# Another order for GpSimd's queue of scatters, weight loads and gathers in a kernel of routed trees

**Trace summary.** The page is one execution under the profiler, slowest core; times in us unless marked ns, Lnnn a source line. Parts: engine busy times, 40 slices in busy tenths (PEclk is TensorE's granted clock), DMA queues, the critical chain, the costliest instruction groups (busy, mean ns, idle before and its releaser), DMA issues.

```text
span 668.6 us, 14895 instructions
## 1 busy us (share of the span) xinstructions
PE 537.2 (80%) x4430; PEld 444.9 (67%) x4430; DVE 403.8 (60%) x1254; ACT 272.1 (41%) x684; POOL 358.6 (54%) x435
## 2 busy tenths in 40 slices
PE   0667999999879996978999997999995822877760
PEld 0335667777658995968899995878874512766650
DVE  6979399999725663645666672566678310665640
ACT  1253466556423442433455545565670300322210
POOL 7160014456777785277714004777557772476772
PEclk9997999999997998988999997999997765999975
DMA  8992124447614669597656542122107435544400
GB/s 267 404 358 76 37 58 108 114 115 231 223 53 144 187 190 337 164 291 240 187 159 175 143 148 91 54 84 84 41 1 268 131 106 140 133 138 123 131 10 0
DMA packets 98904, 99.34 MB, mean 149 GB/s; under 512 B 10101, under 2 KB 83346, under 8 KB 98048
## 3 DMA queue, kind: packets, MB, share of 16 engines
q1 hardware_dynamic: 51696, 46.96, 22.7%
q0 software_dynamic: 13648, 30.32, 14.4%
q10 hardware_dynamic: 33504, 21.27, 12.1%
HBM read 49.85 MB, written 48.58 MB: 147 GB/s over the span
## 4 chain that ended last, share of the span: by engine, by line
PE 64%; DMA 9%; DVE 8%; issue 7%; POOL 5%; ACT 3%; DVEq 0%; SPq 0%; ACTq 0%; POOLq 0%
PE psum L1415 10%; PE psum L1448 9%; DMA rows<-slots 7%; PE psum L1304 5%; PE psum L1500 4%; PE psum L1397 4%; PE psum L1520 4%; POOL slots_f L523 4%; PE psum L1313 3%; PE psum L1430 3%; PE psum L1414 2%; PE psum L1447 2%; DVE arena L323 2%; PE psum L1287 2%; PE psum L1507 2%
## 5 line engine op out<-in xcount | busy, mean ns | idle before, releaser
L463 POOL DMA_INDIRECT slots<-token_rows,dest x96 | 96.5, 1005 | 100.5 <-DVE dest L725 72.5
L1415 PE MATMUL psum<-arena,leaf_place 128*128 x504 | 118.3, 320 | 0.0
L1448 PE MATMUL psum<-arena,leaf_place 128*128 x504 | 115.3, 313 | 0.1
L1397 PE MATMUL psum<-eye,rows 128*128 128x128 f32 x252 | 70.8, 288 | 36.0 <-DMA rows<-slots_f 21.3
L467 POOL DMA_INDIRECT sort_then_gather<-sorted_out,dest x64 | 61.2, 956 | 70.4 <-DMA sorted_out<-leaf_place 47.1
L1415 PEld LDWEIGHTS psum<-arena,leaf_place 128*128 128x128 f32 x504 | 81.0, 202 | 3.7
L530 POOL DMA_INDIRECT out<-leaf_place,arena x63 | 61.6, 979 | 39.0 <-DVE leaf_place L826 21.6
L1448 PEld LDWEIGHTS psum<-arena,leaf_place 128*128 128x128 f32 x504 | 79.7, 199 | 4.1 <-issue 0.2
L323 DVE TENSOR_TENSOR arena<-arena 128x480 f32<-128x480 f32 (+14 forms) x210 | 72.4, 422 | 4.7 <-ACT arena L995 4.6
L1447 PE MATMUL psum<-arena,leafT 72*128 x252 | 57.0, 226 | 20.7 <-issue 17.2
L1069 ACT ACTIVATE leaf_place<-psum 128x384 f32<-128x384 f32 x84 | 41.2, 490 | 78.0 <-PE psum L1430 77.6
(11 more groups left out here) (219 smaller groups left out, 1178.2 us busy)
## 6 DMA issues: line engine op xcount, KB each, us to landing
slots<-arena SPq DMA_DIRECT2D x3, 4032.0 KB, 24.9
rows<-slots SPq DMA_DIRECT2D x63, 192.0 KB
sorted_out<-leaf_place ACTq DMA_DIRECT2D x63, 192.0 KB
slots_f<-unused_row ACTq DMA_DIRECT2D x6, 1349.2 KB
arena<-in_w SPq DMA_DIRECT2D x2, 2176.0 KB, 10.4
arena<-in_w POOLq DMA_DIRECT2D x16, 272.0 KB, 7.0
arena<-in_w SPq DMA_DIRECT2D x2, 2048.0 KB, 12.3
arena<-in_w POOLq DMA_DIRECT2D x16, 256.0 KB, 7.3
```

Source lines behind the costliest of these rows:

```text
L463: pool.indirect_dma_start(slots[r], bass.IndirectOffsetOnAxis(ap=dest[:, t, r:r + 1], axis=0), xn_all[:, t, :], None).then_inc(scattered[r ...
L1397: last = T.transpose(bank(b)[:, t * P:(t + 1) * P], rows[b][:, t, :], eye[:, :])
L1415: last = T.matmul(to, rowsT[b][:, t * P:(t + 1) * P], w1_v[:, bass.ds(g * COLS, COLS)], start=False, stop=True)
L1448: last = T.matmul(to, hidT[b][:, t * P:(t + 1) * P], w2_v[:, bass.ds(g * D, D)], start=False, stop=True)
```

**Timings so far.**

| | before |
|---|---|
| median of 3 runs | 671.32 us |
| lowest, highest | 669.72, 672.97 us |
| profiled execution, its own time | 670.27 us |
| profiled execution, span | 668.6 us |
| PE busy | 537.2 us, 80% of the span |
| POOL (GpSimd) busy | 358.6 us, 54% |
| DVE busy | 403.8 us, 60% |
| ACT busy | 272.1 us, 41% |
| mean granted TensorE clock | 0.916 of full speed |

**Task.**

```python
def _fff(x, nw, nb, w1, b1, w2, b2, act):
    node = zeros
    for _ in range(8):
        logit = einsum('bsd,bsd->bs', x, nw[node]) + nb[node]
        node = 2 * node + 1 + (logit > 0)
    leaf = node - 255
    h = act(einsum('bsd,bsdl->bsl', x, w1[leaf]) + b1[leaf])     # 128 -> 16
    return einsum('bsl,bsld->bsd', h, w2[leaf]) + b2[leaf]       # 16 -> 128

xn = layernorm(x)
q, k, v = _fff(xn, q_...), _fff(xn, k_...), _fff(xn, v_...)      # relu
y = xn + softmax(q @ k.T / sqrt(128)) @ v
ffn = y + _fff(y, f_...)                                         # gelu
out = x + taylor_attention(xn) + ffn
```

**Patch.** Only the order of GpSimd's queue changes, and what it waits for between the pieces. The scatters of q and k now alternate: the 8 tiles of two batches for q, then the same 8 tiles for k. Eight of v's scatters follow. After the wait for the Taylor attention, k's weights are issued in eight pieces (a transfer of w1 and one of w2 each) with three scatters of v behind each piece, and each piece but the first waits until one more trio of an even number has been stored. v's weights are issued in eight pieces as well, with three gathers of q behind each and no wait between them; the last eight gathers of q follow. The number and size of all transfers stay as they were.

```diff
--- before.py
+++ after.py
@@ -456,33 +456,48 @@
             pool.wait_ge(s["bias_stored"], 16 * PARTS)
             load_biases(pool, 0)
             pool.wait_ge(s["zeroed"], 16 * QKV)
-            for r in range(QKV):
-                for t in range(TILES):
-                    if r == 0 and t % TPB == 0:
-                        pool.wait_ge(s["dest_ready"], t // TPB + 1)
-                    pool.indirect_dma_start(slots[r], bass.IndirectOffsetOnAxis(ap=dest[:, t, r:r + 1], axis=0),
-                                            xn_all[:, t, :], None).then_inc(scattered[r], 16)
+
+            def scatter(r, t):
+                pool.indirect_dma_start(slots[r], bass.IndirectOffsetOnAxis(ap=dest[:, t, r:r + 1], axis=0), xn_all[:, t, :],
+                                        None).then_inc(scattered[r], 16)
+
+            for n in range(0, BATCH, 2):
+                for r in range(2):
+                    for t in range(n * TPB, (n + 2) * TPB):
+                        if r == 0 and t % TPB == 0:
+                            pool.wait_ge(s["dest_ready"], t // TPB + 1)
+                        scatter(r, t)
 
             def gather(to, tile, r, at, done):
                 pool.indirect_dma_start(to, None, sorted_out[r], bass.IndirectOffsetOnAxis(ap=at[:, tile, r % QKV:r % QKV + 1],
                                                                                            axis=0)).then_inc(done, 16)
 
-            def load_weights(r):
-
+            def load_piece(r, n):
                 w1_v, w2_v, _, _ = weights(r)
-                load_biases(pool, r)
-                with pool.Fori(0, W_PIECES) as it:
-                    for to, src in ((w1_v, w1[r]), (w2_v, w2[r])):
-                        cols = src.shape[1] // W_PIECES
-                        pool.dma_start(to[:, bass.ds(it * cols, cols)], src[:, bass.ds(it * cols, cols)]).then_inc(w_in[r], 16)
-
+                for to, src in ((w1_v, w1[r]), (w2_v, w2[r])):
+                    cols = src.shape[1] // W_PIECES
+                    pool.dma_start(to[:, n * cols:(n + 1) * cols], src[:, n * cols:(n + 1) * cols]).then_inc(w_in[r], 16)
+
+            BESIDE = 3
+            for t in range(TILES - BESIDE * W_PIECES):
+                scatter(2, t)
             pool.wait_ge(s["t_added"], EARLY)
-            load_weights(1)
+            load_biases(pool, 1)
+            for n in range(W_PIECES):
+                if n:
+                    pool.wait_ge(two["stored"][0], 16 * n)
+                load_piece(1, n)
+                for t in range(TILES - BESIDE * (W_PIECES - n), TILES - BESIDE * (W_PIECES - n - 1)):
+                    scatter(2, t)
 
             for c in range(2):
                 pool.wait_ge(two["stored"][c], 16 * used(1, c))
-            load_weights(2)
-            for t in range(TILES):
+            load_biases(pool, 2)
+            for n in range(W_PIECES):
+                load_piece(2, n)
+                for t in range(BESIDE * n, BESIDE * (n + 1)):
+                    gather(q_all[:, t, :], t, 0, dest, s["q_in"])
+            for t in range(BESIDE * W_PIECES, TILES):
                 gather(q_all[:, t, :], t, 0, dest, s["q_in"])
```

**Forecast.** The prediction took TensorE to bound the q, k and v trees, stalled in two stretches by bursts of weights. Of 9.7 + 10.6 = 20.3 us lost it counted 18 as gained: 671.3 - 18 = 653 us, range 648 to 664.

**Outcome.** Faster: a run takes 1.0% less time than it did.

| | before | after |
|---|---|---|
| median | 670.96 us (4 runs) | 662.18 us (4 runs) |
| lowest, highest | 669.72, 672.97 us | 660.33, 665.29 us |
| span of the profiled execution | 668.6 us | 658.6 us |
| ratio, 95% interval | | 0.9898 [0.9859, 0.9938] |

The account below looks back on a forecast made before the run.

Parts of the forecast that it names:

- What bounds the trees, and the size of the loss: q, k, v trees: TensorE binds; two stretches lack 88 and 96 matmuls, 9.7 and 10.6 us, together 20.3 us.
- That all of this loss comes from the weights: Loads of rows of 9.29 and 10.45 us are caused by k's and v's weights, 4 MB each issued in one go.
- That k's pieces give nearly all of theirs back: k's 4 MB, spread over some 40 us, stop the stall; for k and v together 18 of 20.3 us are gained.
- That the move of k's weights into the start of q's tree costs nothing: No cost counted there; k's eighth pair waits for a store near 249 us, needed near 265 us: early enough.
- That v's pieces give back nearly all of theirs: v's stretch, 285 to 315 us, loses 10.6 us; for k and v together 18 of 20.3 us are gained.
- That v's last piece is in time: It is issued near 316 us, lands near 320, and v's tree asks near 325 us: a small margin.
- The feared opposite: Each of 16 pieces still delays a load of rows on TensorE's path by 1.2 us; 19 us return, about 672 us.

**Why the prediction had the sign right and the size wrong.**

**The main cause.** The change is faster because 4 MB of weights no longer enter the DMA engines in one go in front of the rows that TensorE's next trio needs. A trio is three tiles of rows, one load of SyncE; the 63 trios of q, k and v are counted from 0, and an undisturbed one takes 2.8 us. For k the cause is read from the traces: trios 13 to 23 took 37.53 us with the sixteen transfers issued in one go, 29.01 us with pieces, and 28.35 to 30.03 us in the four other traces that had k's weights in pieces; no kernel put k's weights back. For v it is shown by undoing it: with v's weights put back in one go (and the gathers of q behind them, as before the change) a load of rows of 10.00 us returned, the clock fell to 0.83 in the 30 us around it, and the kernel took 0.9939 [0.9906, 0.9971] of the time before instead of 0.9898 [0.9859, 0.9938]. That is 0.4% for v's part, the two intervals overlapping. Against the kernel with v's pieces held to k's stores, on the same chip and with ten executions each, it is 0.7%: 0.9939 against 0.9870 [0.9829, 0.9910], medians of 662.98 and 658.16 us, the intervals touching at their ends.

**What bounds the trees, and the size of the loss: right.** The forecast counted 88 and 96 matmuls missing in the two stretches with bursts, 9.7 and 10.6 us. By ScalarE's activations the losses were 37.53 - 28 = 9.5 us in trios 13 to 23, and 51.45 - 39.2 = 12.3 us in trios 23 to 37.

**That all of this loss comes from the weights: wrong in part.** The forecast counted the biases (twelve small transfers, 6.1 us of issue ahead of each tree's weights) only as time of GpSimd. In the kernel before, k's biases leave by themselves, the weights from 251.62 us on, and the chain of waits has a late load beside them:

```profile
245.43 4.69 POOL L293 DMA_DIRECT2D arena<-bias_parts  x9
250.11 1.52 POOL L296 DMA_DIRECT2D arena<-bias_parts  x3
```

```profile
247.00 5.68 DMA rows<-slots
```

Trio 16 came 4.39 us behind trio 15, where it took 3.01 us in the kernel after. Beside v's biases the same is seen in the kernel after and in the three with another order of v's part: a load of 4.59 to 5.39 us in the chain, over by the time that the first weights are issued or 0.1 us behind it, and trio 25 coming 3.2 to 4.0 us behind trio 24 instead of 2.8. In the two other traces, the kernel before among them, trio 25 wasn't late beside v's biases. The change cuts up the weights and leaves the biases in one go, so this part of the loss, up to 1.4 us for a tree, was not to be had by it.

**That k's pieces give nearly all of theirs back: right within their own stretch.** It gave 8.5 us. About 1.4 us of them are the loss beside the biases, which left this stretch for the start of q's tree.

**That the move of k's weights into the start of q's tree costs nothing: the step that failed.** The forecast moved k's transfers from 245 us to the start of q's tree and had no term for what they cost there; it only asked whether the pieces come in time. The biases and the first piece now leave at 201.75 to 209.1 us, when q's tree wants its third and fourth trio of rows. Those two loads stand in the chain of waits with 4.16 and 5.94 us, and trios 0 to 13 took 40.40 us instead of 37.69; in three other kernels, with the same code up to there and only v's part changed, on another chip, they took 41.88, 42.36 and 43.82 us. So the start costs 2.7 us, and up to 6.1 us in those, on the path that sets the end. The stretch view shows it. First two stretches of before:

```profile
205.00:210.00 5.00, 5.00 (x33) 4.55 (x32) 3.11 (x14) 1.50 (x5) 3.78 (x5) 0.68 0.30 93
210.00:215.00 5.00, 5.00 (x47) 4.88 (x46) 3.43 (x12) 2.41 (x7) 3.78 (x5) 1.00 0.56 170
```

and the same two after:

```profile
205.00:210.00 5.00, 4.45 (x21) 3.59 (x21) 2.37 (x12) 0.74 (x3) 4.70 (x9) 0.50 0.77 131
210.00:215.00 5.00, 3.38 (x27) 3.10 (x27) 2.82 (x9) 1.74 (x5) 2.36 (x3) 0.95 0.98 216
```

48 matmuls instead of 80. TensorE also stayed longer at its lower clock: granted 0.50 of full speed (1.2 GHz) from 205 to 210 us, where it had risen to 0.68 on average before. That isn't the cause: in the three other kernels with the same code there the clock was 1.00 in this stretch, and their start lost more. Issuing the same transfers later, once a trio is stored, didn't remove the cost: a load of rows of 7.83 us appeared behind them, the trios 0 to 13 took 44.02 us, and the ratio was 0.9893 [0.9813, 0.9973], as without the delay. So the cost goes with the block of biases and first piece, not with the moment at which q's tree begins; this rests on one trace.

**That v's pieces give back nearly all of theirs: mis-sized.** With 18 of 20.3 us counted as gained, some 9 us were meant for each tree; trios 23 to 37 gained 5.35 us and kept a loss of 46.10 - 39.2 = 6.9 us. About 3.4 us of this loss fall in trios 24 to 27 (11.80 us for three trios), beside the biases and the first pieces. The rest seems to go with the pace: the pieces for k wait for stores and come 5.7 to 9.4 us apart, v's have no wait: a piece and three gathers every 5.0 us, at a DMA share of 0.96, with loads of rows of 5.0 to 5.5 us in the chain behind the first piece. With v's pieces also held to k's stores the trios 23 to 37 took 44.37 us, and with the gathers moved behind them 42.20 us; in that last one trios 27 to 35, beside pieces and nothing else of GpSimd's, ran at 2.82 us each, and about 1.9 of the 3.0 us still lost stand in trios 24 to 27. That is one execution each. The ratios, 0.9870 [0.9829, 0.9910] and 0.9877 [0.9792, 0.9962], lie on the faster side of 0.9898, but don't tell these kernels from the change or from each other. The trace of the kernel with k's biases and pieces later, with v's code as in the change, had 52.17 us in this part, in an execution of 670.02 us: such loads of rows fall differently from one execution to the next.

**That v's last piece is in time: right.** The forecast had the last store of q near 271 us and the last piece near 316 us. The store came at 277.0 us, since less was gained ahead of it, the rounds took 5.0 us instead of 5.3, and the last piece was issued at 318.2 us; no wait for weights shows in TensorE's waits.

**The start of trio 0, 2.3 us later, isn't shown to be the change's.** With the same code up to there three kernels, on another chip, had it at 205.7 to 206.3 us, earlier than the 207.55 us before; with the biases held back it came at 207.51 us, no earlier. So of the 9 us that the forecast had too much, about 2.7 stand at the start of q's tree, 3.7 in v's part, 0.5 in k's own stretch and 2.3 in this start, whose cause stays open.

**The feared opposite,** every piece delaying rows until the gain was gone, was half true: 16 pieces each at 1.2 us were feared. What came was 2.7 us at the start and 6.9 us left in v's part.

**What stays open.** How the loss at the start divides between the twelve transfers of biases and the first 0.5 MB of weights behind them, since no kernel parted them. Each alone costs less than the two together: biases alone up to 1.4 us, as above, and a piece with the scatters behind it 0 to 1.7 us in k's part of the five traces with pieces, against 2.7 to 6.3 us for the block. Why the biases, small as they are, delay the rows is open too. In the kernel before the change, the stretch from 285 to 290 us, which begins while v's biases are being issued (280.5 to 286.6 us), has

```profile
285.00:290.00 5.00, 3.72 (x33) 3.33 (x31) 3.01 (x9) 2.25 (x6) 4.49 (x10) 1.00 0.98 176
```

a DMA share of 0.98 for only 176 GB/s, where its weights from 260 to 265 us reach 391 GB/s at 1.05; and nine of the twelve bias transfers put 64 KB each into only 8 partitions. The Trainium skill, page "DMA: Bandwidth & Descriptors", section "Back-pressure in remote DMA", says for transfers between cores that a saturated port of the destination stalls the source engine's other queues too. No run here shows whether that is at work in these loads from DRAM. The biases spread over the pieces would have told; that wasn't tried.

**What to carry to other kernels.**

A large prefetch issued in one go can stall a pipeline that needs a small load every few microseconds, even with the DMA engines at half load on average; here, cutting it up and pacing it by the consumer's own progress gave most of that back in k's part. Before counting the gain, look at the place into which the work moves as closely as at the place it leaves: there it met a pipeline just starting, and 2.7 us of k's 8.5 us were lost. Look at the small transfers ahead of the big ones too: the twelve of biases delayed loads by themselves. Pace every part, and count the DMA share that remains: loads of rows were late at 0.96, and less so at 0.90 and 0.79.

**What the runs showed of the hardware.**

- Beside 4 MB of queued weights, a load of rows of 192 KB took 9.29 and 10.45 us in the chain of waits; beside pieces of 0.5 MB it took 5.0 to 5.5 us in the kernel after, and up to 7.88 us in another execution with the same pieces for v. Beside the biases alone it took 3.28 to 5.68 us in five traces. The Trainium skill, page "DMA: Bandwidth & Descriptors", section "Queues, rings and completion order", says that a DMA engine takes turns between the queues that have work, one packet at a time. The traces show that having a queue of its own didn't protect SyncE's small load; they don't show the turns.
- GpSimd's scatters beside the Taylor attention showed little cost: with sixteen in a row for two batches instead of eight, VectorE's last addition of that part came at 200.77 us instead of 199.24 us in the two traces, and between 198.96 and 199.77 us in the four others.
- Executions of one kernel vary by more than the effects in question: 654.65 to 665.59 us in ten runs with v's pieces paced, and the kernel before on the same chip went from 664.19 to 675.31 us in 19 runs. A difference of 2 us between such kernels can't be told from four to ten runs.
